# Rotary sums on VectorE instead of GpSimd, three products of the next layer issued earlier, and the first chunk's output product, centring and variance placed inside the attention

**Profiler page.** How to read it: one execution, slowest core, us unless ns; L and a number is a source line. 1 busy time by engine, 2 the same in 40 slices (tenths; PEclk the granted TensorE clock), 3 DMA queues, 4 the chain that set the end, 5 groups by cost and what they waited for, 6 DMA issues and landing times. The chain is left out here.

```text
span 1382.2 us, 23405 instructions
## 1 busy us (share of the span) xinstructions
PE 1125.5 (81%) x8754; PEld 610.2 (44%) x8754; DVE 918.2 (66%) x1802; ACT 744.6 (54%) x1672; POOL 291.1 (21%) x228
## 2 busy tenths in 40 slices
PE   4987888788698788877969878877887977897787
PEld 4752453254375254325447326423635732632352
DVE  5548965984454995697445598478645468748864
ACT  1356565486235676449523558554843454845573
POOL 0105211510100520242020252033202033204310
PEclk9798899899869889989986989997997798999899
DMA  6004101310100310140010131032001014004200
GB/s 264 11 9 130 43 2 46 107 29 16 33 1 28 118 36 1 62 118 2 15 34 1 60 93 29 0 99 80 18 0 33 2 61 118 2 0 123 58 17 16
DMA packets 39197, 66.19 MB, mean 48 GB/s; under 512 B 5408, under 2 KB 19232, under 8 KB 37152
## 3 DMA queue, kind: packets, MB, share of 16 engines
q1 hardware_dynamic: 37920, 62.43, 14.8%
q10 hardware_dynamic: 1152, 2.10, 0.4%
HBM read 13.12 MB, written 2.10 MB: 11 GB/s over the span
## 5 line engine op out<-in xcount | busy, mean ns | idle before, releaser
L497 POOL TENSOR_TENSOR qk<-pc,ps_ 128x512 f32<-128x512 f32 x128 | 194.2, 1517 | 576.7 <-DVE ps_ L1065 576.7
L1065 DVE TENSOR_TENSOR ps_<-rot,tab_s 128x512 f32<-128x512 f32 x128 | 171.8, 1342 | 26.2 <-DMA rot<-raw 26.1
L513 PE MATMUL bank<-hTz,wb_s 128*128 128x512 f32 x256 | 140.2, 678 | 4.2 <-ACT sq L1006 4.2
L1002 ACT ACTIVATE raw<-bank,vec_s 128x512 f32<-128x512 f32 x128 | 89.9, 702 | 83.2 <-PE bank L513 48.6
L1063 DVE TENSOR_TENSOR pc<-raw,tab_s 128x512 f32<-128x512 f32 x128 | 109.3, 854 | 18.2 <-ACT raw L1002 18.0
L503 POOL TENSOR_TENSOR prob<-prob,recb 128x512 f32<-128x512 f32 x64 | 66.5, 1039 | 258.9 <-DVE recb L1133 258.9
L897 ACT ACTIVATE prob<-bank,negb,inv_norm 128x128 f32<-128x128 f32 x256 | 120.9, 577 | 0.3 <-DVE negb L1112 0.2
L903 ACT ACTIVATE prob<-bank,negb,inv_norm 128x128 f32<-128x128 f32 x256 | 104.5, 597 | 0.0
L513 PE MATMUL bank<-hTz,w_s 128*128 128x512 f32 (+1 forms) x192 | 87.8, 602 | 12.2 <-DVE hTz L1152 12.2
L667 PE MATMUL bank<-probT,vS 128*64 128x64 f32 x1024 | 66.9, 229 | 31.3 <-issue 26.9
L1110 DVE TENSOR_REDUCE negb<-bank 128x8 f32<-128x1024 f32 x64 | 78.2, 1221 | 18.9 <-PE bank L637 18.5
(11 more groups left out here) (156 smaller groups left out, 2086.1 us busy)
## 6 DMA issues: line engine op xcount, KB each, us to landing
rot<-raw SPq DMA_DIRECT2D x256, 128.0 KB, 2.1
vS<-vB SPq DMA_DIRECT2D x24, 512.0 KB, 4.4
vS<-vB SPq DMA_DIRECT2D x8, 384.0 KB, 6.6
xn_tok<-x SPq DMA_DIRECT2D x5, 512.0 KB, 3.4
tab_s<-tabs SPq DMA_DIRECT2D x1, 2048.0 KB, 20.8
vS<-x SPq DMA_DIRECT2D x4, 512.0 KB, 3.7
out<-vS SPq DMA_DIRECT2D x8, 256.0 KB, 2.4
wb_s<-wb SPq DMA_DIRECT2D x1, 1536.0 KB, 16.7
```

The source lines that it names most:

```text
L497: pool.tensor_tensor(dst, pc[:, j % 2, :], ps_[:, j % 2, :], ALU.add).then_inc(sum_rdy, 1)
L513: mm = pe.matmul(bank[0:m, i % RING, 0:n], lhs, rhs, start=(q == 0), stop=(q == len(parts) - 1))
L1002: act.activation(raw[:, jb % 4, :], bank[:, i % RING, :], ACT.Identity, scale=vec_s[:, g:g + 1]).then_inc(raw_rdy, 1)
L1065: dve.tensor_tensor(ps_[:, j % 2, :], rot[:, jb % 4, :], st, ALU.mult).then_inc(prod_rdy, 1)
```

**Starting point.**

- runs, us: 1393.65, 1382.79, 1391.7; median 1391.7
- profiled execution, us: 1383.82
- its span from first to last instruction, us: 1382.2
- PE busy: 1125.5 us, 81%
- DVE busy: 918.2 us, 66%
- ACT busy: 744.6 us, 54%
- POOL busy: 291.1 us, 21%
- mean granted TensorE clock: 0.892 of 2.4 GHz

**Computes.**

```python
def _layer(x, wqkv, qs, ksc, wo, lg, lb, w1, b1, w2, b2):
    h = shift_token(x)                 # half of the features from the token before
    q, k, v = split(h @ wqkv)
    q = l2norm(q) * qs;  k = l2norm(k) * ksc
    q, k = rotary_xpos(q, k)           # q * cos + rotate_half(q) * sin, both scaled
    o = local_attention(q, k, v)       # windows of 64, the one before looked at too
    x = x + o @ wo
    h = shift_token(x)
    h = (h - mean(h)) / sqrt(var(h) + 1e-5) * lg + lb
    a, g = split(h @ w1 + b1)          # 341 hidden features each
    return x + (a * gelu(g)) @ w2 + b2
...
xn = _layernorm(x)
return x + attn_ref(xn, ...) + ffn_ref(xn, ...)
```

**Change tried.** Three things are done, in each batch.

1. The sum `pc + ps_` of branch B goes from POOL to DVE. A new function `rotated` issues it, one pair late: after the cosine product of pair k comes the sum of pair k-1, then the sine product of pair k. The last sum of a layer stands before the norms of chunk 1. POOL keeps the sums of branch A and its scaling in the attention.
2. The first three products of layer 1's chunk 0 are issued between layer 0's last hidden products and its last w2 product. They have numbers of their own in the ring ("ahead"), and the last w2 product gets a number behind them ("last").
3. Bank 6 is taken from the heads and called `early`; the heads of all tiles go to bank 7. In step 6 of the attention PE makes the output product of chunk 0 into `early`, and DVE adds it to x and shifts. In step 7 PE makes the centring product of chunk 0; ACT copies and squares it before it copies the heads of tile 7; behind the weighing of tile 7 PE makes the mean of the squares. The tail has only chunk 1 of these three products. Centred values lie in `sq` instead of `raw`, and the logarithms of the two chunks keep their order.

```diff
@@ -64,9 +64,10 @@
-    STAGES += [(f"qk{_l}0", 8)] + [("a_ln_mean", 2)] * (_l == 0) + [(f"v{_l}0", 4), (f"qk{_l}1", 12), (f"v{_l}1", 4)]
-    STAGES += [(f"wo{_l}", 2), (f"a_hid{_l}0", 2), (f"ln{_l}", 2), (f"a_hid{_l}1", 2),
-               (f"ln{_l}_mean", 2), (f"a_out{_l}", 1), (f"ffn{_l}", 14)]
+    STAGES += [(f"qk{_l}0", 8 if _l == 0 else 5)] + [("a_ln_mean", 2)] * (_l == 0) + [(f"v{_l}0", 4), (f"qk{_l}1", 12), (f"v{_l}1", 4)]
+    STAGES += [(f"wo{_l}", 1), (f"a_hid{_l}0", 2), (f"ln{_l}", 1), (f"a_hid{_l}1", 2),
+               (f"ln{_l}_mean", 1), (f"a_out{_l}", 1), (f"ffn{_l}", 13)]
+    STAGES += [("ahead", 3)] * (_l == 0) + [(f"last{_l}", 1)]
@@ -78,6 +79,8 @@
 def qk_use(l, c, k):
...
+    if l and c == 0:
+        return USE0["ahead"] + k if k < 3 else USE0[f"qk{l}{c}"] + k - 3
...
@@ -96,6 +99,8 @@
         return USE0[f"ffn{l}"] + (k if k < 6 else 8)
+    if k == 6:
+        return USE0[f"last{l}"]
...
@@ -190,6 +195,7 @@
         turn_bank, head_bank = (bank[:, 4, :], bank[:, 5, :]), (bank[:, 6, :], bank[:, 7, :])
+        early = bank[:, 6, :]
...
@@ -488,12 +500,7 @@
                 else:
-                    pool.wait_ge(prod_rdy, j - 4 + 1)
-                    dst = qk[:, qk_tile(k), cc(c)]
-                if br == 0 and c == 0 and k == 0:
-                    pool.wait_ge(mm_full, USE0["a_wo"] + 4)
-                elif br > 0 and c == 0 and k == 0:
-                    pool.wait_ge(win_scored, on(br, 0))
+                    continue
...
@@ -658,13 +665,13 @@
         pe.wait_ge(v_shifted, 32 * (l * CHUNKS + t // TPC + 1))
-        if on(l, t) >= 2:
-            pe.wait_ge(on_rdy, on(l, t) - 1)
+        if on(l, t):
+            pe.wait_ge(on_rdy, on(l, t))
...
-                    mm = pe.matmul(head_bank[t % 2][64 * g:64 * g + 64,
+                    mm = pe.matmul(head_bank[1][64 * g:64 * g + 64,
...
@@ -678,9 +685,21 @@
                 window_turn(l, t - 1)
+            if t == 6:
+                pe.wait_ge(on_rdy, on(l, TPC))
+                for f in range(4):
+                    mm = pe.matmul(early, wob_s[:, l, f, :], oT[:, f, cc(0)], start=(f == 0),
+                                   stop=(f == 3))
+                mm.then_inc(early_sum, 1)
+            if t == 7:
+                pe.wait_ge(shift_rdy, l * 4 + 3)
+                pe.matmul(early, center_s[:, :], hT[:, cc(0)], start=True, stop=True)\
+                  .then_inc(early_cen, 1)
...
+        pe.wait_ge(early_copied, l + 1)
+        pe.matmul(early, ones_s[:, 0:P], sq[:, 0, :], start=True, stop=True).then_inc(early_mean, 1)
...
@@ -784,7 +803,8 @@
                 u, at = qk_use(l, c, k), qk_tile(k) * P
-                product(u, [(wb_s[:, l, at:at + P], hT[:, cc(c)])])
+                if l == 0 or c or k >= 3:
+                    product(u, [(wb_s[:, l, at:at + P], hT[:, cc(c)])])
...
@@ -805,14 +825,14 @@
         window_attention(l)
-        for c in range(CHUNKS):
-            pe.wait_ge(on_rdy, on(l, (c + 1) * TPC))
-            product(USE0[f"wo{l}"] + c, [(wob_s[:, l, f, :], oT[:, f, cc(c)]) for f in range(4)])
+        pe.wait_ge(on_rdy, on(l, TILES))
+        product(USE0[f"wo{l}"], [(wob_s[:, l, f, :], oT[:, f, cc(1)]) for f in range(4)])
         a_hidden(l, 0)
-        layernorm(f"ln{l}", lambda c: hT[:, cc(c)],
-                  lambda c: pe.wait_ge(shift_rdy, l * 4 + 2 + c + 1))
+        pe.wait_ge(shift_rdy, l * 4 + 4)
+        product(USE0[f"ln{l}"], [(center_s[:, :], hT[:, cc(1)])])
         a_hidden(l, 1)
-        ln_mean(f"ln{l}")
+        taken(pe, USE0[f"ln{l}"])
+        product(USE0[f"ln{l}_mean"], [(ones_s[:, 0:P], sq[:, 1, :])])
...
@@ -833,6 +853,11 @@
         mlp_hidden(1, (1, 2))
+        if l == 0:
+            pe.wait_ge(shift_rdy, 5)
+            for k in range(3):
+                at = qk_tile(k) * P
+                product(qk_use(1, 0, k), [(wb_s[:, 1, at:at + P], hT[:, cc(0)])])
...
@@ -917,7 +942,7 @@
         act.activation(oT[:, :, t * P:(t + 1) * P],
-                       head_bank[t % 2].rearrange("p (f q) -> p f q", f=4), ACT.Copy).then_inc(on_rdy, 1)
+                       head_bank[1].rearrange("p (f q) -> p f q", f=4), ACT.Copy).then_inc(on_rdy, 1)
...
@@ -929,6 +954,9 @@
         window_lay(l, TILES - 1)
+        act.wait_ge(early_cen, l + 1)
+        act.activation(sq[:, 2, :], early, ACT.Copy)
+        act.activation(sq[:, 0, :], early, ACT.Square).then_inc(early_copied, 1)
...
@@ -1022,9 +1050,21 @@
         a_hidden(l, 0)
-        layernorm(f"ln{l}")
+        i = USE0[f"ln{l}"]
+        act.wait_ge(mm_full, i + 1)
+        act.activation(sq[:, 3, :], bank[:, i % RING, :], ACT.Copy)
+        act.activation(sq[:, 1, :], bank[:, i % RING, :], ACT.Square).then_inc(drained[i % RING], 1)
         a_hidden(l, 1)
-        ln_root(f"ln{l}")
+        i = USE0[f"ln{l}_mean"]
+        act.wait_ge(early_mean, l + 1)
+        act.activation(pc[:, 0, :], early, ACT.Ln, bias=eps_s[:, 0:1]).then_inc(early_log, 1)
+        act.wait_ge(mm_full, i + 1)
+        act.activation(pc[:, 1, :], bank[:, i % RING, :], ACT.Ln,
+                       bias=eps_s[:, 0:1]).then_inc(drained[i % RING], 1)
+        act.wait_ge(early_log, l + 1)
+        act.activation(ps_[:, 0, :], pc[:, 0, :], ACT.Exp, scale=-0.5).then_inc(rstd_rdy, 1)
+        taken(act, i)
+        act.activation(ps_[:, 1, :], pc[:, 1, :], ACT.Exp, scale=-0.5).then_inc(rstd_rdy, 1)
...
@@ -1041,6 +1081,19 @@
     link = linker(dve, v_link)
+    def rotated(l, c, k):
+        if k < 0:
+            c, k = c - 1, k + B_QK
+        j = pair(l, c, k)
+        if j == 4:
+            dve.wait_ge(mm_full, USE0["a_wo"] + 4)
+        elif c == 0 and k == 0:
+            dve.wait_ge(win_scored, on(l, 0))
+        dve.wait_ge(prod_rdy, j - 4 + 1)
+        dve.tensor_tensor(qk[:, qk_tile(k), cc(c)], pc[:, j % 2, :], ps_[:, j % 2, :],
+                          ALU.add).then_inc(sum_rdy, 1)
...
@@ -1061,10 +1114,10 @@
             dve.tensor_tensor(pc[:, j % 2, :], raw[:, jb % 4, :], ct, ALU.mult)
+            if c or k:
+                rotated(br, c, k - 1)
             dve.wait_ge(rot_rdy[jb % 4], 32 * (jb // 4 + 1))
             dve.tensor_tensor(ps_[:, j % 2, :], rot[:, jb % 4, :], st, ALU.mult).then_inc(prod_rdy, 1)
-    RAWLN = {"a_ln": 0, "ln0": 2 + 16, "ln1": 2 + 16 + 2 + 16}
...
@@ -1139,16 +1192,22 @@
             window_scale(l, t)
+            if t == 6:
+                dve.wait_ge(early_sum, l + 1)
+                dve.tensor_tensor(xc(0), early, xc(0), ALU.add).then_inc(early_added, 1)
+                dve.wait_ge(early_added, l + 1)
+                shift(0)
...
-            dve.wait_ge(raw_rdy, RAWLN[name] + c + 1)
+            if name == "a_ln":
+                dve.wait_ge(raw_rdy, c + 1)
...
-                dst, centred, root = hT[:, cc(c)], raw[:, c, :], ps_[:, c, :]
+                dst, centred, root = hT[:, cc(c)], sq[:, 2 + c, :], ps_[:, c, :]
...
@@ -1223,6 +1282,7 @@
                 layernorm("a_ln")
+        rotated(l, 1, B_QK - 1)
...
@@ -1232,13 +1292,11 @@
         window_attention(l)
-        for c in range(CHUNKS):
-            i = USE0[f"wo{l}"] + c
-            dve.wait_ge(mm_full, i + 1)
-            dve.tensor_tensor(xc(c), bank[:, i % RING, :], xc(c), ALU.add)\
-               .then_inc(drained[i % RING], 1)
-            taken(dve, i)
-            shift(c)
+        i = USE0[f"wo{l}"]
+        dve.wait_ge(mm_full, i + 1)
+        dve.tensor_tensor(xc(1), bank[:, i % RING, :], xc(1), ALU.add).then_inc(drained[i % RING], 1)
+        taken(dve, i)
+        shift(1)
```

More of the change, by code:

```diff
@@ L254, in program @@
         out_done = sem("out_stored")
+        early_sum = sem("first_head_sum_ready")
+        early_added = sem("first_head_sum_added")
+        early_cen = sem("first_centred_ready")
+        early_copied = sem("first_centred_copied")
+        early_mean = sem("first_variance_ready")
+        early_log = sem("first_variance_log")
         v_link = sem("vector_step")
@@ L418, in values_use @@
             return USE0[f"v{br}{t // TPC}"] + t % TPC
-        RAW0 = {0: 2, 1: 2 + 16 + 2}
+        RAW0 = {0: 2, 1: 2 + 16}
         def on(l, t):
```

**Predicted.** DVE, slowed by POOL, was taken to bound the rotary stage and ACT the attention. Terms of 20.0 + 4.6 + 16.8 = 41.4 us, taken off the median 1391.7, gave 1350 us, range 1331 to 1367.

**Outcome.** Run time went down by 4.7%.

The changed kernel takes 1322.8 us (median of four runs, 1321.9 to 1327.6) against 1391.7 for the kernel before (three runs): a ratio of 0.9528, 95% interval 0.9471 to 0.9585. A fourth run of the kernel before took 1812.7 us and is left out, and every ratio here compares the means of the runs that lie within 1.5% of the fastest of their kernel. The forecast was 1350 with a range from 1331 to 1367, so the gain was called rightly and sized too small. The profiled execution took 1321.9 us, its span is 1320.3, and what follows compares the two profiled spans, 1382.2 and 1320.3: 61.9 us.

A forecast was written before the change was run, and what follows sets the result against it.

The forecast's parts named there:

- a wait for pair 8 in both layers: Rotary stage: DVE would wait in both layers for the exchange of chunk 1's first query and key tile.
- Part 1: Rotary stage: sums on DVE shorten each query or key tile from 2.28 to 1.86 us; 20.0 us over eight layers.
- pair 8 moves by 1.26 us: Rotary stage, chunk 0: ACT's copy of pair 7 comes 1.26 us earlier, and chunk 1's first tile moves with it.
- From pair 8's sine product to the first scaling: Rotary stage, chunk 1, pairs 8 to 11: 7.44 us become ten operations, 6.2 us, saving 1.24 us per layer.
- From the first scaling to pair 15's sine product: Rotary stage, pairs 12 to 15: cosine product gives back 0.69 us, sum costs 0.62, so DVE gains nothing.
- The last sum, 0.6 us, now stands before the norms: End of the rotary stage: DVE's added sum of 0.6 us is covered by PE's chain, so it costs zero.
- Part 2: End of layer 0's MLP: three products fill PE's 1.82 us idle gap; 1.16 us per batch, 4.6 us in all.
- Part 3: Attention and tail: chunk 0's early work saves 3.9 us per tail, less 1.8 us delay; eight tails give 16.8 us.
- The bounds given for part 2: Gain per batch at layer 0's last MLP product: from -0.8 us, only the delay left, to +2 us.
- the delay in part 3: Attention, tiles 6 and 7: early product delays tile 7 by 1.8 us, bounds 1.4 to 3.1; single heads bank costs nothing.
- The rival at 1325: Rotary stage gives 26 us plus 8 to 10 in norms and layernorm, early exchange landing, tails 3.4 each; chance 0.10.
- a rule of the Trainium skill: Attention tails: early product would keep PE fast in two low-clock tails, an estimated 1.3 us more each, outside the sum.

The follow-up runs named there:

- part 1 alone: Kernel before, with only the rotary pair sums moved from POOL to DVE: 1368.3 us, ratio 0.9826.
- part 2 alone: Kernel before, with only three products of layer 1 put ahead of layer 0's last MLP product: ratio 0.9888 from five of ten runs, median of all ten 1386.3 us.
- the two pads: An idle POOL fill of some 2 us at each batch's end, on the kernel before (1389.2 us, ratio 0.9954) and on the changed kernel (1336.8 us, ratio 0.9617).

**Why the prediction was wrong.**

- **Direction and the main mechanisms were right.** Sine products of 0.69 us, a pair of 1.81 (1.86 forecast), a wait for pair 8 in both layers, no idle time before the last MLP product and before tile 5, 16.33 us in the tail (16.15 forecast): each sign named beforehand is there.
- **Part 1 was mis-sized: 20.0 forecast, 29.8 measured.** Four terms make the difference.
  - Up to pair 8 the sum came out by luck: 10.6 us over eight layers for 10.1. In layer 1 it is 1.75 us each instead of 1.26. In layer 0 it is 2.5, 0.1, 0.0 and 1.0 us in the four batches, so there "pair 8 moves by 1.26 us" failed. ACT reaches the values 1.4 us earlier, but PE makes a part of them at 1.2 GHz in every batch of the changed kernel, and before in the first and last batch alone. The values' products in layer 0 of batch 2, before and after:

```profile
461.19 1.88 PE L513 MATMUL bank<-wb_s,hTz 128*128 128x512 f32 x4
```

```profile
443.88 2.83 PE L520 MATMUL bank<-wb_s,hTz 128*128 128x512 f32 x4
```

  - From pair 8's sine product to the first scaling 1.41 us per layer come back instead of 1.24: an undisturbed step is 0.60 us, not 0.62.
  - From the first scaling to pair 15's sine product 0.37 us come back, where the forecast had zero. With the term before it that makes 14.3 us for 9.9.
  - The step that failed outright is "The last sum, 0.6 us, now stands before the norms, and PE's chain covers it. Zero." Nothing covers it: from the last sine product to the first window maxima DVE is not idle in the changed kernel, and it was idle at most 0.33 us before, so what DVE saves there counts. POOL's last sum had run beside the norms and stretched one of their small operations, to between 0.80 and 1.23 us; it takes 0.20 now. That is 0.3 us per layer, 2.4 over eight. The last batch, layer 1, before and after:

```profile
1291.30 0.68 DVE L1065 TENSOR_TENSOR ps_<-rot,tab_s 128x512 f32<-128x512 f32 x1
...
1292.06 1.27 POOL L497 TENSOR_TENSOR qk<-pc,ps_ 128x512 f32<-128x512 f32 x1 [1.23 <-DVE ps_ L1065]
...
1292.55 0.83 DVE L296 TENSOR_SCALAR inv_norm<-nw 128x64 int32<-128x64 int32 x1
...
1296.59 1.23 DVE L1110 TENSOR_REDUCE negb<-bank 128x8 f32<-128x1024 f32 x1
```

```profile
1232.09 0.69 DVE L1120 TENSOR_TENSOR ps_<-rot,tab_s 128x512 f32<-128x512 f32 x1
1232.81 0.69 DVE L1095 TENSOR_TENSOR qk<-pc,ps_ 128x512 f32<-128x512 f32 x1
...
1233.67 0.20 DVE L308 TENSOR_SCALAR inv_norm<-nw 128x64 int32<-128x64 int32 x1
...
1237.00 1.22 DVE L1163 TENSOR_REDUCE negb<-bank 128x8 f32<-128x1024 f32 x1
```

  Another 2.6 us come back from there to the first exponential, unevenly (0 to 0.9 us) and only 1.4 with part 1 alone; that they are part 1's is not shown.
- **Part 2 was right at 4.6 us,** though only together with part 1.
- **Part 3: 16.8 forecast, 19.6 measured.** A tail gave 3.7 (3.9 forecast). From the weighing of tile 0 to that of tile 7 are 1.74 to 1.98 us more in the six attentions where the clock was full before (1.8 forecast). In the two of layer 0 that had the low clock the delay doesn't show: they have the full clock now. These two make up most of the 4.3 us by which the attentions took less than forecast.
- **The clock was treated as fixed.** The sum took each untouched stage at its length in one execution, and put branch A's stage at nothing. Branch A's stage has no fixed length: 30.7 to 40.1 us in the eleven profiles, with the same code. 7.9 us came from there, by the place of the clock.
- **The base and the bounds.** The sum was taken off a median that lay 8 us above the profile from which its terms came. The bounds given for part 2 (-0.8 to +2 us per batch) and for the delay in part 3 (1.4 to 3.1 us per tail) make a gain of 23.2 to 48.0 us, which off that median is 1344 to 1369; the stated 1335 to 1362 comes near only if taken off the profiled execution. Part 1 and the untouched stages had no bounds, and there most of the miss lies.
- **The rival at 1325** lies nearest to the result, but not on its own ground: it needed an exchange of pair 8 that lands early, and DVE waits longer for it than before.

The prediction weighed a rule of the Trainium skill (TensorE: Matmul & The Clock Gate, What's actually happening), by which the low clock is the default and activity releases it. In those two attentions the way from the weighing of tile 0 to that of tile 7 was 28.56 and 28.61 us before and is 28.47 and 28.76 now, where the other two of layer 0 grew from 26.79 and 26.91 to 28.74 and 28.75. So each of the two gained some 1.8 us against the others; by the rule it was an estimated 1.3, and the trace agrees in kind. In the six us before the last weighing the granted clock is 1.00 in all 48 tails of the six profiles with the early block, and 0.58 to 0.72 in 12 of the 40 tails of the five without it. That is not yet a proof of the cause: part 2 alone, without the block, has none either.

What stays open: why the low clock falls where it does in a batch. That idle time alone, with no change of work, moves it is shown by the two pads. That the time at which a stage begins fixes it is not: batch 2 of the changed kernel had 30.7 us in one execution and 37.0 in another.

**What to carry to other kernels.**

Here two engines that add and multiply between the same kind of tiles cost more than one engine doing both; read the stretched instruction beside the one that overlaps it, and count the small operations behind the last overlap too. Before a stage's length goes into a sum as a constant, look at whether it recurs at that length in all batches and at which granted clock; if not, give it a range, and test with an idle pad whether a gain is work or place. When a chain is shortened, look at who is awaited next: here the transfer behind two larger ones was worth another 22 us.

**What was not expected of the hardware.**

- A pad of some 2 us in each batch, with no other change, left one kernel as fast as it was (ratio 0.9954) and cost the other 14 us; branch A's stage was shorter in the first profile and longer in the second, at granted clocks from 0.83 down to 0.62.
- Two matmuls took 1.04 us at a granted clock of 1.00 in one kernel and 1.91 us at 0.51 in another that differs only in where three earlier products stand.
- One needless addition on POOL per pair, 1.55 us on average and awaited only two pairs later, cost 98 us over the kernel, of which 88 lie in the rotary stages, 0.69 us per pair.
